# Splitting the feed-forward up weights at the end of attention instead of in the feed-forward part

## The edit

W3 and W1 are loaded whole, with b3, b1, Wg and bg, by the sync queue behind the last skewed loads of attention, into buffers that attention no longer uses: the two raw buffers hold the weights, the position table and the raw q and k rows become their high parts, and the first skew and pskew buffers their low parts. VectorE writes the high parts in the first slot after the last unit, at its fourth step, and GpSimd subtracts them behind its bias addition there. ScalarE's and GpSimd's splits in the feed-forward part and the loads there go away. TensorE waits for both splits once, ahead of the first unit. The buffers concerned are allocated for the whole kernel.

```diff
--- before.py
+++ after.py
@@ -433,6 +433,17 @@
                                         bv_row[:].unsqueeze(1).to_broadcast([P, 4, D]), ALU.add).then_inc(v_done, 1)
 
 
+def up_weights(keep):
+
+    w3, w1 = (keep["raw"][i][:].rearrange("p a t s -> p (a t s)").rearrange("p (e h) -> p e h", e=NE) for i in range(2))
+    flat = lambda x, r: x.rearrange(r)[:, 0:NE * HID].rearrange("p (e h) -> p e h", e=NE)
+    w3_hi = flat(keep["tab"][:].rearrange("p a h s -> p (a h s)").bitcast(F32R), "p f -> p f")
+    w1_hi = flat(keep["rawqk"][:].rearrange("p a t -> p (a t)").bitcast(F32R), "p f -> p f")
+    w3_lo = flat(keep["skew0"][:].bitcast(F32R), "p t c -> p (t c)")
+    w1_lo = flat(keep["pskew0"][:].bitcast(F32R), "p a c -> p (a c)")
+    return w3, w1, w3_hi, w1_hi, w3_lo, w1_lo
+
+
 def attention(nc, a, scr, keep):
 
 
@@ -449,10 +460,10 @@
         qst, kst = ([keep[n][:, i] for i in range(4)] for n in ("qst", "kst"))
         rawq, rawk = keep["rawq"], keep["rawk"]
         vst = [sb(f"vst{i}", [P, NT, 32]) for i in range(2)]
-        raw = [sb(f"raw{i}", [P, 2, NT, S]) for i in range(2)]
+        raw = keep["raw"]
         fix = sb("fix", [P, NT, S])
-        skew = [sb(f"skew{i}", [P, NT, NEAR]) for i in range(2)]
-        pskew = [sb(f"pskew{i}", [P, 2, HALF + NT // 2 * 2 * S + HALF]) for i in range(2)]
+        skew = [keep["skew0"], sb("skew1", [P, NT, NEAR])]
+        pskew = [keep["pskew0"], sb("pskew1", [P, 2, HALF + NT // 2 * 2 * S + HALF])]
         near = [sb(f"near{i}", [P, NT, NEAR]) for i in range(2)]
         probs = keep["probs"]
         st = sb("st", [P, NT, 2])
@@ -607,6 +618,17 @@
                                           [[2 * S - 1, P], [2 * P * 2 * S, NT // 2], [1, 2 * S]])
                             sp.dma_start(pskew[i][:, odd, HALF:HALF + NT // 2 * 2 * S], src).then_inc(skew_in[i], 16)
 
+            w3, w1 = up_weights(keep)[0:2]
+            for kind in range(2):
+                sp.wait_ge(skew_out[kind], 16 * UNITS)
+            for w, name in ((w3, "W3"), (w1, "W1")):
+                sp.dma_start(w, a["L0_ffn_" + name].rearrange("e d h -> d e h")).then_inc(keep["w_in2"], 16)
+            with nc.allow_non_contiguous_dma(reason="bias columns"):
+                sp.dma_start(keep["b3"][:], a["L0_ffn_b3"].rearrange("e (c p) -> p e c", p=P)).then_inc(keep["b_up"], 16)
+                sp.dma_start(keep["b1"][:], a["L0_ffn_b1"].rearrange("e (c p) -> p e c", p=P)).then_inc(keep["b_up"], 16)
+            sp.dma_start(keep["wg"][:], a["L0_ffn_Wg"]).then_inc(keep["w_gate"], 16)
+            sp.dma_start(keep["bg"][:], a["L0_ffn_bg"].partition_broadcast(P)).then_inc(keep["w_gate"], 16)
+
         @block.gpsimd
         def _(pool):
             for i in range(2):
@@ -641,6 +663,12 @@
                         nc.gpsimd.tensor_tensor(keep["xb"][:], keep["xb"][:],
                                                 keep["bo_row"][:].unsqueeze(1).to_broadcast([P, B * NT, D]),
                                                 ALU.add).then_inc(xb_done, 1)
+                        w3, w1, w3_hi, w1_hi, w3_lo, w1_lo = up_weights(keep)
+                        pool.wait_ge(near_done, NT * (UNITS - 1))
+                        pool.wait_ge(nat_done, NT * (UNITS - 1))
+                        for n, (w, hi, lo) in enumerate(((w3, w3_hi, w3_lo), (w1, w1_hi, w1_lo))):
+                            pool.wait_ge(keep["w_hi_done"], n + 1)
+                            nc.gpsimd.tensor_tensor(lo, w, hi, ALU.subtract).then_inc(keep["w_lo_done"], 1)
                     continue
                 r = raw[u % 2]
                 for kind in range(2):
@@ -925,6 +953,13 @@
                         nc.vector.reduce_max(st[:, t, 1:2], nat[t % 2][:, hi - lo:T], AX_X).then_inc(far_done, 1)
                     if t == FIN_AT and unit(s - 2):
                         finish(s - 2)
+                    if s == UNITS and t == 3:
+
+                        w3, w1, w3_hi, w1_hi = up_weights(keep)[0:4]
+                        v.wait_ge(keep["w_in2"], 32)
+                        v.wait_ge(raw_done, 4 * UNITS)
+                        for hi, w in ((w3_hi, w3), (w1_hi, w1)):
+                            nc.vector.tensor_copy(hi, w).then_inc(keep["w_hi_done"], 1)
                     if t in SUB_AT and unit(s - 1):
 
                         u = s - 1
@@ -968,16 +1003,10 @@
             return ctx.enter_context(nc.semaphore(name))
 
         ident = keep["ident"]
-        w1 = sb("w1", [P, NE, HID])
-        w3 = sb("w3", [P, NE, HID])
-
-        w1_hi, w3_hi, w1_lo, w3_lo = (sb(n, [P, NE, HID], F32R) for n in ("w1_hi", "w3_hi", "w1_lo", "w3_lo"))
+        w3_hi, w1_hi, w3_lo, w1_lo = up_weights(keep)[2:6]
         x_hi, x_lo = (sb(n, [P, NTOK, P], F32R) for n in ("x_hi", "x_lo"))
         w2 = sb("w2", [P, NE, 2, D])
-        b1 = sb("b1", [P, NE, 2])
-        b3 = sb("b3", [P, NE, 2])
-        wg = sb("wg", [P, NE])
-        bg = sb("bg", [P, NE])
+        b1, b3, wg, bg = (keep[n] for n in ("b1", "b3", "wg", "bg"))
         wf = sb("wf", [P, D])
         bf = sb("bf", [P, D])
         b2rep = sb("b2rep", [P, D])
@@ -1009,11 +1038,11 @@
         UP = 5
         DOWN, SIDE = (5, 6), 7
 
-        w_first, w_rest, w_gate, b_up = sem("w_first"), sem("w_rest"), sem("w_gate"), sem("b_up")
+        w_gate, b_up = keep["w_gate"], keep["b_up"]
         w2_in, b2_in, wf_in, mk = sem("w2_in"), sem("b2_in"), sem("wf_in"), sem("mk")
         ctxT, ctxT_c, proj, yadd = sem("ctxT"), sem("ctxT_c"), sem("proj"), sem("yadd")
         dv, rs, rt, rr, x1_done, x1_bf = (sem(n) for n in ("dv", "rs", "rt", "rr", "x1_done", "x1_bf"))
-        w_hi_done, w_lo_done, x_lo_first, x_lo_rest = (sem(n) for n in ("w_hi_done", "w_lo_done", "x_lo_first", "x_lo_rest"))
+        x_lo_first, x_lo_rest = sem("x_lo_first"), sem("x_lo_rest")
         x1T, x1T_c, lg, lgc = sem("x1T"), sem("x1T_c"), sem("lg"), sem("lgc")
         glog, gexp, gwd, gwTd, gwTc, bd = (sem(n) for n in ("glog", "gexp", "gwd", "gwTd", "gwTc", "bd"))
         up, h3c, hgd, hsd, down, mixed = (sem(n) for n in ("up", "h3c", "hgd", "hsd", "down", "mixed"))
@@ -1040,17 +1069,6 @@
 
         @block.sync
         def _(sp):
-            w1v, w3v = (a["L0_ffn_" + n].rearrange("e d h -> d e h") for n in ("W1", "W3"))
-
-            sp.dma_start(w3[:, 0:2], w3v[:, 0:2]).then_inc(w_first, 16)
-            sp.dma_start(w1[:, 0:2], w1v[:, 0:2]).then_inc(w_first, 16)
-            with nc.allow_non_contiguous_dma(reason="bias columns"):
-                sp.dma_start(b3[:], a["L0_ffn_b3"].rearrange("e (c p) -> p e c", p=P)).then_inc(b_up, 16)
-                sp.dma_start(b1[:], a["L0_ffn_b1"].rearrange("e (c p) -> p e c", p=P)).then_inc(b_up, 16)
-            sp.dma_start(wg[:], a["L0_ffn_Wg"]).then_inc(w_gate, 16)
-            sp.dma_start(bg[:], a["L0_ffn_bg"].partition_broadcast(P)).then_inc(w_gate, 16)
-            sp.dma_start(w3[:, 2:NE], w3v[:, 2:NE]).then_inc(w_rest, 16)
-            sp.dma_start(w1[:, 2:NE], w1v[:, 2:NE]).then_inc(w_rest, 16)
             sp.dma_start(w2[:], a["L0_ffn_W2"].rearrange("e (c p) o -> p e c o", p=P)).then_inc(w2_in, 16)
             for i in range(NTOK):
                 sp.dma_start(b2rep[i * NE:(i + 1) * NE, :], a["L0_ffn_b2"]).then_inc(b2_in, 16)
@@ -1074,18 +1092,6 @@
             pool.wait_ge(mk, 5)
             nc.gpsimd.affine_select(out=later[:], in_=later[:], compare_op=ALU.is_ge, fill=0.0, base=-1,
                                     pattern=[[-1, NE], [1, NE]], channel_multiplier=0).then_inc(mk, 1)
-            def low(c):
-
-                pool.wait_ge(w_hi_done, 2 * c + 2)
-                for lo, hi, w in ((w3_lo, w3_hi, w3), (w1_lo, w1_hi, w1)):
-                    nc.gpsimd.tensor_tensor(lo[:, 2 * c:2 * c + 2], w[:, 2 * c:2 * c + 2], hi[:, 2 * c:2 * c + 2],
-                                            ALU.subtract).then_inc(w_lo_done, 1)
-
-            pool.wait_ge(w_first, 32)
-            low(0)
-            pool.wait_ge(w_rest, 32)
-            for c in (1, 2, 3):
-                low(c)
             for g in range(1, GROUPS):
 
                 pool.wait_ge(x1T_c, g + 1)
@@ -1172,10 +1178,10 @@
             pe.wait_ge(x1T_c, 1)
             k = 0
             for n, (g, e, c) in enumerate(units):
-                if g == 0 and e % 2 == 0 and c == 0:
-
-                    pe.wait_ge(w_hi_done, e + 2)
-                    pe.wait_ge(w_lo_done, e + 2)
+                if n == 0:
+
+                    pe.wait_ge(keep["w_hi_done"], 2)
+                    pe.wait_ge(keep["w_lo_done"], 2)
                 if n % PER_GROUP == 0 and 0 < g:
 
                     pe.wait_ge(x1T_c, g + 1)
@@ -1251,15 +1257,6 @@
                 nc.scalar.activation(x_hi[:, 4 * g:4 * g + 4, :].rearrange("p t d -> p (t d)"), ps[bank][:], ACT.Copy)
                 copy_group(g, bank, x1T_c)
 
-            def high(c):
-
-                if c == 0:
-                    act.wait_ge(w_first, 32)
-                elif c == 1:
-                    act.wait_ge(w_rest, 32)
```

(20 more changed lines are left out.)

## What the kernel has to compute

```python
# attention, per head: scores = QK^T + c2p + p2c, softmax, times V; then
x = _layernorm(x + ctx @ Wo.T + bo)
# feed-forward: 8 experts (NE), hidden width 256 (HID)
gating = softmax(X @ Wg + bg)
h1 = einsum('bsd,edh->bseh', X, W1) + b1
h3 = einsum('bsd,edh->bseh', X, W3) + b3
h = silu(h1 * h3)
expert_outputs = einsum('bseh,eho->bseo', h, W2) + b2
mixed = sum(top-2 gate weights * their expert outputs)
x = _layernorm(x + mixed @ Wf + bf)
```

## Where the time went without the edit

| | |
|---|---|
| median of 3 runs | 804.41 us (804.16 to 806.56) |
| profiled execution, its own time | 807.13 us |
| its span in the profile | 805.4 us |
| TensorE busy | 731.3 us (91%) |
| VectorE busy | 617.6 us (77%) |
| ScalarE busy | 514.7 us (64%) |
| GpSimd busy | 401.4 us (50%) |
| mean granted TensorE clock | 0.956 |

### One profiled run, no edit

How to read it: one execution, slowest core, us unless ns; L and a number is a source line. 1 busy time by engine, 2 the same in 40 slices (tenths; PEclk the granted TensorE clock), 3 DMA queues, 4 the chain that set the end, 5 groups by cost and what they waited for, 6 DMA issues and landing times. The chain is left out here.

```text
span 805.4 us, 17662 instructions
## 1 busy us (share of the span) xinstructions
PE 731.3 (91%) x5701; PEld 503.2 (62%) x5701; DVE 617.6 (77%) x1549; ACT 514.7 (64%) x970; POOL 401.4 (50%) x684
## 2 busy tenths in 40 slices
PE   5437799999999999999999999999877879999995
PEld 3235466666666666666666666666435658988884
DVE  4835798899989998999899889989806575565565
ACT  4621377777777777777777777776663753445563
POOL 8346657765776577657766776672201820000004
PEclk9759799999999999999999999999997889999999
DMA  6568778777867887788688777875006000000001
GB/s 186 149 195 259 229 227 268 219 216 244 254 205 221 231 260 206 226 247 244 200 233 248 239 204 231 250 231 167 1 1 166 3 1 2 1 1 1 1 1 52
DMA packets 166857, 131.27 MB, mean 163 GB/s; under 512 B 13408, under 2 KB 156384, under 8 KB 166768
## 3 DMA queue, kind: packets, MB, share of 16 engines
q1 hardware_dynamic: 165936, 129.68, 54.2%
q0 software_dynamic: 256, 0.33, 0.2%
q10 hardware_dynamic: 576, 0.13, 0.1%
HBM read 89.02 MB, written 40.83 MB: 161 GB/s over the span
## 5 line engine op out<-in xcount | busy, mean ns | idle before, releaser
L842 ACT ACTIVATE probs<-tps 128x512 f32<-128x512 f32 x512 | 278.4, 597 | 118.3 <-PE tps L740 97.3
L925 DVE TENSOR_REDUCE st<-nat 128x1 f32<-128x640 f32 (+1 forms) x256 | 217.9, 851 | 0.0
L657 POOL TENSOR_SCALAR fix<-cmask,raw 128x128 f32<-128x128 f32 x248 | 95.4, 403 | 159.0 <-ACT raw L864 159.0
L921 DVE CUSTOM_DVE_ANT_0 near<-nat,skew 128x384 f32<-128x384 f32 (+1 forms) x256 | 132.4, 517 | 53.8 <-PE nat L705 31.1
L692 PE MATMUL nat<-kst,qst 126*128 126x192 bf16 (+7 forms) x1056 | 156.0, 271 | 10.3 <-DMA pskew<-skew_ring 7.0
L661 POOL TENSOR_TENSOR raw<-raw,fix 128x1024 f32<-128x1024 f32 x62 | 146.6, 2364 | 5.2
L733 PE MATMUL tps<-qst,kst 128*128 128x512 bf16 (+3 forms) x512 | 140.2, 306 | 1.6 <-ACT probs L842 0.9
L776 PE MATMUL pv<-probs,vst 128*32 128x512 f32 x1024 | 137.3, 608 | 0.8 <-ACT probs L842 0.8
L740 PE MATMUL tps<-ident,near 128*128 128x128 f32 x704 | 129.0, 275 | 0.0
L692 PEld LDWEIGHTS nat<-kst,qst 126*128 126x128 bf16 x1056 | 78.9, 97 | 67.8 <-issue 38.2
L1417 DVE SCALAR_TENSOR_TENSOR hg<-pf,b,h3b 128x512 f32<-128x512 f32 x64 | 47.7, 747 | 65.4 <-ACT h3b L1298 60.1
(11 more groups left out here) (190 smaller groups left out, 1024.0 us busy)
## 6 DMA issues: line engine op xcount, KB each, us to landing
skew_ring<-raw SPq DMA_DIRECT2D x64, 512.0 KB, 4.1
skew<-skew_ring SPq DMA_DIRECT2D x32, 1024.0 KB, 6.4
pskew<-skew_ring SPq DMA_DIRECT2D x64, 512.0 KB, 6.0
kst<-kparts SPq DMA_DIRECT2D x32, 96.0 KB
skew_ring<-zeros SPq DMA_DIRECT2D x1, 2048.0 KB
kst<-kparts SPq DMA_DIRECT2D x32, 64.0 KB
qparts<-probs SPq DMA_DIRECT2D x6, 256.0 KB, 3.2
kparts<-probs SPq DMA_DIRECT2D x6, 256.0 KB, 4.2
```

The source lines that it names most:

```text
L657: last = nc.gpsimd.tensor_scalar(fix[:, t, :], mask[:], r[:, kind, t, col:col + 1], 0.0, ALU.mult, ALU.add)
L842: nc.scalar.activation(probs[:, n, :], tps[n % 2][:], ACT.Exp, scale=SCALE).then_inc(exp_done, 1)
L921: nc.vector.tensor_tensor_reduce(out=near[u % 2][:, t, x0:x1], in0=nat[t % 2][:, 0:hi - lo], in1=skew[u % 2][:, t, x0:x1], scale=1.0, scal ...
L925: nc.vector.reduce_max(st[:, t, 1:2], nat[t % 2][:, hi - lo:T], AX_X).then_inc(far_done, 1)
```

## Expected

A serial chain through ScalarE, VectorE and TensorE was taken as the bound until the TensorE-bound expert loop. 2.7 + 2.5 = 5.2 us, perhaps half a microsecond more from the clock, off 804.4 gave 798.9 us, range 795.8 to 801.8.

## On the chip

Run time went down by 0.83%.

The kernel after takes 798.77 us (median of 4 executions, 798.22 to 799.89) against 804.28 us before (4 executions), 5.5 us less. The ratio estimated from all executions is 0.9917, with a 95% interval of 0.9897 to 0.9938; the quotient of the two medians, 0.9931, lies inside it. The profiled execution of after took 798.22 us, with a span of 796.5 us.

A forecast was written before the change was run, and what follows sets the result against it.

The forecast's parts named there:

- The first expert product comes 2.7 us earlier: Head of the feed-forward part: without the split, ScalarE gains 0.9 to 1.1 us and VectorE 1.7 us, some 2.7 us.
- ScalarE's split costs 0.9 to 1.1 us there: Ahead of the first normalisation: a 1.14 us split delays ScalarE's root, whose statistics are ready; removal gives 0.9 to 1.1 us.
- Half a microsecond from a steadier TensorE clock: On TensorE: perhaps half a microsecond more gained, on top of the 5.2 us sum.
- Then 2.5 us more up to the gate logits, as ScalarE becomes the limit: Last group's normalisation and copies: ScalarE loses two splits of about 1.15 us; the last copied group is ready 2.5 us earlier.
- The gate product's collision moves to a neighbour, net nothing: At the gates: the 3.08 us product meets a GpSimd operation, which moves earlier and should hit a neighbour; net nothing.
- The moved work ends near 595 us, without a wait: End of attention: two casts and two subtractions fill idle time, ending near 595 us, before the feed-forward part at 604.
- The case for a slower kernel, weights that land late: Late weights push casts and subtractions past the feed-forward start, holding the first expert product: about 808 us; slower, chance 0.03.
- Nothing is given back later: After the gate logits, to the end: the head's gain should arrive almost whole; the sum has no loss term.

## Afterwards

### Why the prediction's time came true and what in it was wrong

The kernel went from 804.28 to 798.77 us, and 798.9 had been forecast. The main cause of the gain is that the splitting of the weights has left the feed-forward part: GpSimd's eight subtractions made VectorE's normalisations wait, and ScalarE's eight copies stood ahead of the transposed groups. With the loads early and both splits left where they were, the kernel took 805.49 us against 804.51, no gain, and the feed-forward part 201.31 us; with the splits moved as well, that part took 193.17 us (201.36 before). The direction was right, and so was the main mechanism. The agreement of the number to 0.1 us is luck: the part gained 8.2 us where 5.2 to 5.7 had been forecast, and the start of the part moved by up to 3.7 us from profile to profile.

1. *The first expert product comes 2.7 us earlier: too small.* It came 4.07 us earlier. VectorE's stall gave 1.69 us (2.80 to 1.11 us for four normalisations), as forecast. With only GpSimd's subtractions put back, they took 2.66 us again. The rest is ScalarE's share and the clock's, the next two points: 1.69 + 0.81 + 1.57 = 4.07.
2. *ScalarE's split costs 0.9 to 1.1 us there: right only at the low clock, and then 0.8 us.* The stretch from the end of the second group's statistics to the first normalisation fell from 0.90 to 0.10 us. With only GpSimd's subtractions put back, at the same granted clock as before (0.57), the normalisation started 0.81 us earlier than before, and this is ScalarE's share. At a clock of 1.00 the split cost nothing: with only the loads moved, ScalarE's split in its old place, the normalisation started at 7.24 us as in the kernel after, and with ScalarE's copies alone put back the first product came at 10.35 us against 10.30. VectorE does two residuals with statistics ahead of its first reciprocal; the normalisation waits for the later of this chain and ScalarE's. The forecast read ScalarE's row alone. The reciprocal ahead of the normalisation, in the kernel before and with GpSimd's subtractions alone put back:

```profile
613.45 0.18 DVE L1346 RECIPROCAL rstd<-rstd 128x4 f32<-128x4 f32 x1 [0.69 <-ACT rstd L1266]
```

```profile
610.41 0.14 DVE L1353 RECIPROCAL rstd<-rstd 128x4 f32<-128x4 f32 x1
```

3. *Half a microsecond from a steadier TensorE clock: too small.* The first residual came 0.90 us earlier, and the second group's statistics another 0.68 us earlier, since TensorE's projections ran at a granted clock of 1.00 instead of 0.57. At the first normalisation the clock was worth 1.57 us: 8.81 us with GpSimd's subtractions alone put back, where the clock was 0.57 again, against 7.24 in the kernel after. With the loads alone moved it was 1.00. So no single part of the change is shown to set it, and this share of the gain may come and go with small changes of timing. Two profiles of the kernel before agree in that stretch (0.57, 0.57), as do two of after (1.00, 1.00). The Trainium skill, page "TensorE: Matmul & The Clock Gate", Part 1, says that the count of slow matmuls varies between executions of one kernel. The trace agrees for the second 8 us of the part: two profiles of the kernel after have 0.79 and 0.95 there.
4. *Then 2.5 us more up to the gate logits, as ScalarE becomes the limit: the limit was right, the size low.* The stretch from the first h1*h3 to the logits went from 10.55 to 7.22 us, 3.3 us less. The forecast counted two splits of about 1.15 us in ScalarE's row there; three of 1.16 us stand ahead of the last transposed group, 3.5 us in all. With only ScalarE's copies back the stretch took 10.40 us, with only GpSimd's subtractions back 12.15 us: either alone keeps it as long as before. The two costs ran side by side and could only be had together.
5. *The gate product's collision moves to a neighbour, net nothing: it moved, but the net was 1.4 us gained.* The product fell from 3.08 to 0.29 us and the subtraction of the maxima beside it rose from 0.42 to 3.44 us. In its old place the whole collision was added to the chain. In its new place it runs beside work of ScalarE for which VectorE had idled 1.36 us before: the table load (1.28 us) ahead of the gate exponential. From the start of that subtraction to the start of the last product of the gate weights it took 14.75 us before (642.82 to 657.57) and 13.35 after (634.87 to 648.22). First the kernel before:

```profile
642.82 0.42 DVE L1428 TENSOR_TENSOR logit<-logit,gmax 128x128 f32<-128x128 f32 x1
...
643.81 1.28 ACT L1308 ACT_TABLE_LOAD   x1
...
645.45 0.29 DVE L1432 TENSOR_REDUCE gmax<-gate 128x16 f32<-128x128 f32 x1 [1.36 <-ACT gate L1308]
```

The kernel after, where ScalarE now waits for VectorE:

```profile
635.57 1.28 ACT L1302 ACT_TABLE_LOAD   x1
...
638.35 0.31 ACT L1302 ACTIVATE gate<-logit 128x128 f32<-128x128 f32 x1 [1.50 <-DVE logit L1422]
...
638.90 0.27 DVE L1426 TENSOR_REDUCE gmax<-gate 128x16 f32<-128x128 f32 x1
```

The whole stretch from the logits to the first down product became 1.88 us shorter. The 1.40 us are most of that; another 0.63 us came behind that product's start (3.38 us before, 2.75 after), where the up matmuls start 0.43 us apart before and 0.23 us after (granted clock 0.57 and 1.00 in the 8 us ahead of the down product), and 0.15 us were lost ahead of the subtraction. With GpSimd's bias addition held back until the gates were done, 1.7 us more came off: the collision that had been written off as neutral was still a cost on the path.
6. *The moved work ends near 595 us, without a wait: right.* GpSimd ended at 594.2 us and VectorE's casts started at once behind its other work, at 583.0 us, in the kernel after. The case for a slower kernel, weights that land late, did not come about.
7. *Nothing is given back later: missed.* From the first down product to the end the part took 144.45 us before and 145.53 after, 1.1 us more. In the expert loop the up matmuls follow one another every 0.228 us before and 0.233 us after:

The kernel before, TensorE in the timeline:

```profile
716.38 0.39 PE L1192 MATMUL pf<-x_hi,w_hi 128*128 128x512 f32 x1
716.61 0.39 PE L1193 MATMUL pf<-x_hi,w_lo 128*128 128x512 f32 x1
...
718.20 0.39 PE L1197 MATMUL pf<-x_lo,w_hi 128*128 128x512 f32 x1
```

The kernel after, again from the first to the ninth start:

```profile
706.70 0.39 PE L1198 MATMUL pf<-x_hi,rawqk 128*128 128x512 f32 x1
706.93 0.39 PE L1199 MATMUL pf<-x_hi,pskew 128*128 128x512 f32 x1
...
708.56 0.39 PE L1203 MATMUL pf<-x_lo,rawqk 128*128 128x512 f32 x1
```

Eight steps take 718.20 - 716.38 = 1.82 us before and 708.56 - 706.70 = 1.86 us after. All kernels with the reused weight buffers needed 145.5 to 146.0 us for the same stretch, also with the splits unmoved, and both profiles of the kernel before 144.4 to 144.5. So it goes with the kernels that reuse attention's buffers. Whether where the weights or x lie is the cause was not tried.

The sum: 4.07 + 3.33 + 1.88 - 0.01 - 1.08 = 8.2 us in the feed-forward part, where 5.2 to 5.7 had been forecast. The medians differ by 5.5 us in the first comparison, and by 7.6 us in a second one (806.66 and 799.09 us). That whole times show less than the part in the first comparison fits a scatter ahead of it: the fourth attention unit's row maxima were complete between 129.2 and 133.3 us over eight profiles, and from there to the feed-forward part every kernel took 472.1 to 473.5 us. For the executions without a profile this is not shown. One whole time stays unexplained: with ScalarE's copies alone put back the part took 196.26 us, 5.1 us less than before, but the kernel took 803.53 us, as long as the kernel before within the noise (ratio 0.9999, 0.998 to 1.0018).

GpSimd's hold on VectorE is what the Trainium skill describes on the page "SBUF — State Buffer", section "Who interferes with whom": the two engines share a port pair under an exclusive lock, taken by a VectorE tensor_scalar in its two-port mode; a VectorE operation with two SBUF inputs contends with a GpSimd operation that reads SBUF. The trace agrees: four normalisations 1.11 us alone and 2.66 us beside two subtractions, the 128x128 subtraction of maxima 0.29 us alone and 3.44 us beside the bias addition.

### What to carry to other kernels

Where two engines' side work stands ahead of one join, take each away alone before giving it a price: here either alone kept the stretch at 10.4 us or more, and both together gave 3.3 us. Work on GpSimd filled time in which it had idled, but it held up short VectorE operations beside it; after moving such work, look where GpSimd's next long operation now falls, since holding back one of 4.6 us until the gates were done was worth 1.7 us. Before calling a moved collision neutral, look at what the held engine would have waited for anyway: here 1.4 us of it were hidden. And compare the stretch that a change touches, not only whole times, when the start of the kernel scatters by more than the change is worth.

### What the runs showed of the hardware

- A 128x128 subtraction on VectorE with both inputs in SBUF took 0.29 us, and 3.44 us when it came 1.3 us after the start of GpSimd's 4.61 us addition: it ended only with that addition (634.87 + 3.44 = 638.31 against 633.56 + 4.61 = 638.17). In a second profile of the kernel after it started at 632.84 us, 0.17 us ahead of the addition and while GpSimd's operation before that was still running, and was held through both, for 4.87 us.
- The granted clock in the first 8 us of the feed-forward part was 0.57 in three profiles and 1.00 in five, with TensorE busy 7.2 to 7.4 us of 8 in the former (37 or 38 matmuls) and 5.8 in the latter (48). In the 10 us ahead it was busy 6.9 us at a clock of 1.00 in all eight.
- A sequence of matmuls of the same shape and type at the same granted clock (1.00) started 0.228 us apart in the kernel before and 0.233 us apart in the kernel after, whose weights lie in other buffers.
